# Another order of 26 block products: 60 left-tile additions on GpSimd, 6 on VectorE, three right sides added in PSUM

## The diff under test

The 26 products are the same in content and are taken in another order; a few of them go elsewhere in the list, so other neighbours share a carried sum, other right sums build on each other, and the tables of additions, slots and loads follow. The exception for step 25 (OTHER_ORDER) goes. VectorE makes six additions of left tiles instead of one, GpSimd 60 instead of 65, and three right sides instead of two are added by VectorE in PSUM. One of the two blocks kept in a first spill is 21 instead of 22.

```diff
 PRODUCTS = [
     ((43,), (31, 41), (31, 41)),
     ((43, -34), (32, 41), (42, -31)),
+    ((34,), (32, 42), (32, 42)),
+    ((14, 44, -34, -42), (42, -41), (42,)),
     ((13, 31), (11, -32), (31, -12)),
     ((31,), (32, -12), (-12, -32)),
-    ((23, 34, -31, -33), (32,), (-31, -32)),
-    ((13, 32, 43, -33), (31, -32), (-31,)),
-    ((34,), (32, 42), (32, 42)),
-    ((14, 44, -34, -42), (42, -41), (42,)),
-    ((23,), (21, 31), (21, 22, 31, 32)),
-    ((32, -23), (21, 31, -32), (22, 31, 32)),
-    ((32,), (22, 32, -21, -31), (22, 32)),
     ((14, -41), (12, 22, 42), (12, 22, -42)),
     ((14, 22, -21, -24, -32, -41), (22,), (22,)),
     ((14, -24, -41), (22, 42), (41, 42, -21, -22)),
     ((24, 44, -14, -43), (41,), (41, 42)),
     ((24, 42, -14), (22, 42, -41), (41, 42, -21)),
     ((42,), (21, 41, -22, -42), (41, -21)),
     ((41,), (11, 22, 42), (12, 41, -21)),
-    ((14,), (12, 22, 41), (11, 21, 42)),
-    ((22, 42, -12, -23), (21,), (21,)),
-    ((13,), (31, -11), (11, 31)),
+    ((11, 41, -12, -31), (12, -11), (12,)),
+    ((23,), (21, 31), (21, 22, 31, 32)),
+    ((32, -23), (21, 31, -32), (22, 31, 32)),
+    ((32,), (22, 32, -21, -31), (22, 32)),
+    ((23, 34, -31, -33), (32,), (-31, -32)),
+    ((13, 32, 43, -33), (31, -32), (-31,)),
     ((21, 41, -14), (12, 22), (11, 12, 21, 22)),
     ((11, 13, -21, -41), (11,), (11, 12)),
     ((12, -21, -41), (12, 22, -11), (11, 12, 21)),
     ((12,), (11, 21, -12, -22), (11, 21)),
-    ((11, 41, -12, -31), (12, -11), (12,)),
+    ((13,), (31, -11), (11, 31)),
+    ((14,), (12, 22, 41), (11, 21, 42)),
+    ((22, 42, -12, -23), (21,), (21,)),
 ]
...
-OTHER_ORDER = {
...
+GPSIMD_ADDS = {
+    5: [(2, 0)], 8: [(3, 0)], 14: [(6, 0), (6, 1), (6, 2)], 20: [(7, 0), (7, 1), (7, 2), (12, 0)], 22: [(13, 0)],
+    24: [(14, 0)], 32: [(14, 1), (14, 2), (14, 3), (15, 0), (15, 1), (15, 2), (15, 3)],
+    40: [(18, 0), (18, 1), (18, 2), (19, 0), (19, 1), (19, 2)], 42: [(20, 0)], 44: [(21, 0)],
+    56: [(26, 0), (26, 1), (26, 2), (27, 0), (27, 1), (27, 2)], 62: [(30, 0), (31, 0)], 64: [(34, 0)],
+    66: [(34, 1)], 76: [(34, 2), (35, 0), (35, 1), (35, 2), (36, 0), (36, 1), (36, 2), (37, 0), (37, 1), (37, 2)],
+    78: [(38, 0)], 84: [(39, 0), (40, 0), (40, 1)], 85: [(41, 0), (41, 1)], 86: [(42, 0)], 88: [(43, 0)],
+    104: [(50, 0), (50, 1), (50, 2)], 105: [(51, 0), (51, 1), (51, 2)],
 }
...
 VECTOR_ADDS = {
-    114: [(24, 3)],
+    30: [(8, 0)], 38: [(9, 0)], 92: [(20, 1)], 100: [(21, 1)], 182: [(38, 1)], 187: [(39, 1)],
 }
...
-SPILLED = (11, 22)
+SPILLED = (11, 21)
 FREED = (42, 32)
...
-R_BY_VECTOR = (5, 7)
+R_BY_VECTOR = (4, 13, 18)
...
-def split_of(t):
-
-    return OTHER_ORDER[t][1] if t in OTHER_ORDER else LEFTS[t // SP][2]
...
-        (r, b), _ = split_of(t)
+        (r, b), _ = LEFTS[t // SP][2]
         return TILE[SP * r + t % SP, b]
...
-            if t in OTHER_ORDER:
-                events = OTHER_ORDER[t][0].get(i, events)
...
-                    wait_left(act, split_of(t)[1], t % SP)
+                    wait_left(act, LEFTS[t // SP][2][1], t % SP)
```

More of the change, by code:

```diff
@@ L71 @@
      ((1, 34), ("added", 1, 0))),
-    (((13, (("split", 2),)), (31, (("added", 2, 0), ("split", 3)))),
-     (((2, 13), (2, 13), (2, 31), 1, (("landed", 2, 13), ("landed", 2, 31))),),
-     ((2, 13), ("added", 2, 0))),
-    ((),
-     (),
[L79 to L125, removed]
-    ((),
-     (),
-     ((12, 24), ("added", 12, 0))),
@@ L131 @@
[L131 to L140, removed]
+    (((34, (("split", 2), ("added", 3, 1))),),
+     (),
+     ((2, 34), ("landed", 2, 34))),
@@ new lines @@
+    (((14, (("split", 3),)), (44, (("added", 3, 0),)), (42, (("added", 3, 2),))),
+     (((3, 14), (3, 14), (3, 44), 1, (("landed", 3, 14), ("landed", 3, 44))),
+      ((3, 14), (3, 14), (2, 34), -1, (("added", 3, 0), ("landed", 2, 34))),
+      ((3, 14), (3, 14), (3, 42), -1, (("added", 3, 1), ("landed", 3, 42)))),
+     ((3, 14), ("added", 3, 2))),
+    (((13, (("split", 4),)), (31, (("added", 4, 0), ("split", 5)))),
+     (((4, 13), (4, 13), (4, 31), 1, (("landed", 4, 13), ("landed", 4, 31))),),
+     ((4, 13), ("added", 4, 0))),
@@ new lines @@
+    ((),
+     (),
+     ((4, 31), ("landed", 4, 31))),
+    (((14, (("split", 6), ("added", 7, 0))), (41, (("added", 6, 0),))),
+     (((6, 14), (6, 14), (6, 41), -1, (("landed", 6, 14), ("landed", 6, 41))),),
+     ((6, 14), ("added", 6, 0))),
+    (((24, (("split", 10),)), (22, (("split", 7),)), (21, (("added", 7, 1),)), (32, (("added", 7, 2),))),
+     (((7, 24), (6, 14), (7, 24), -1, (("added", 6, 0), ("landed", 7, 24))),
+      ((7, 22), (7, 22), (7, 21), -1, (("landed", 7, 22), ("landed", 7, 21))),
+      ((7, 22), (7, 22), (7, 32), -1, (("added", 7, 1), ("landed", 7, 32))),
+      ((7, 22), (7, 22), (7, 24), 1, (("added", 7, 2), ("added", 7, 0)))),
+     ((7, 22), ("added", 7, 3))),
@@ new lines @@
+    ((),
+     (),
+     ((7, 24), ("added", 7, 0))),
+    (((44, (("split", 9),)), (43, (("added", 9, 0),)), (41, (("added", 9, 2), ("added", 10, 1), ("split", 12)))),
+     (((9, 44), (9, 44), (9, 43), -1, (("landed", 9, 44), ("landed", 9, 43))),
+      ((9, 44), (9, 44), (7, 24), -1, (("added", 9, 0), ("added", 7, 0))),
+      ((9, 44), (9, 44), (9, 41), -1, (("added", 9, 1), ("landed", 9, 41)))),
+     ((9, 44), ("added", 9, 2))),
+    (((42, (("added", 10, 0), ("split", 11))),),
+     (((7, 24), (10, 42), (7, 24), -1, (("landed", 10, 42), ("added", 7, 3), ("split", 8), ("added", 9, 1))),
+      ((7, 24), (7, 24), (9, 41), -1, (("added", 10, 0), ("landed", 9, 41)))),
+     ((7, 24), ("added", 10, 1))),
@@ L142 @@
     ((),
      (),
-     ((15, 42), ("landed", 15, 42))),
+     ((10, 42), ("landed", 10, 42))),
     ((),
      (),
-     ((14, 41), ("landed", 14, 41))),
-    (((14, (("split", 18),)),),
-     (),
[L152 to L158, removed]
@@ L160 @@
-    (((13, (("split", 20),)),),
-     (),
[L162 to L172, removed]
@@ L174 @@
-    (((12, (("added", 23, 0), ("split", 24))),),
-     (((21, 21), (23, 12), (21, 21), -1, (("landed", 23, 12), ("added", 21, 1), ("added", 22, 1))),),
-     ((21, 21), ("added", 23, 0))),
-    ((),
-     (),
[L180 to L186, removed]
-]
@@ L189 @@
-OTHER_ORDER = {
[L190 to L193, removed]
-GPSIMD_ADDS = {
[8 rows of a table removed]
+     ((9, 41), ("landed", 9, 41))),
+    (((11, (("split", 13),)), (41, (("added", 13, 0),)), (12, (("added", 13, 1),)), (31, (("added", 13, 2),))),
+     (((13, 11), (13, 11), (13, 41), 1, (("landed", 13, 11), ("landed", 13, 41))),
+      ((13, 11), (13, 11), (13, 12), -1, (("added", 13, 0), ("landed", 13, 12))),
+      ((13, 11), (13, 11), (13, 31), -1, (("added", 13, 1), ("landed", 13, 31)))),
+     ((13, 11), ("added", 13, 2))),
@@ new lines @@
+    (((23, (("split", 14), ("added", 15, 0))),),
+     (),
+     ((14, 23), ("landed", 14, 23))),
+    (((32, (("split", 15),)),),
+     (((15, 32), (15, 32), (14, 23), -1, (("landed", 15, 32), ("landed", 14, 23))),),
+     ((15, 32), ("added", 15, 0))),
+    (((32, (("split", 16),)),),
+     (),
+     ((16, 32), ("landed", 16, 32))),
+    (((23, (("split", 17),)), (34, (("added", 17, 0),)), (31, (("added", 17, 1),)),
+      (33, (("added", 17, 2), ("added", 18, 2)))),
+     (((17, 23), (17, 23), (17, 34), 1, (("landed", 17, 23), ("landed", 17, 34))),
+      ((17, 23), (17, 23), (17, 31), -1, (("added", 17, 0), ("landed", 17, 31))),
+      ((17, 23), (17, 23), (17, 33), -1, (("added", 17, 1), ("landed", 17, 33)))),
+     ((17, 23), ("added", 17, 2))),
@@ new lines @@
+    (((13, (("split", 18),)), (32, (("added", 18, 0),)), (43, (("added", 18, 1),))),
+     (((18, 13), (18, 13), (18, 32), 1, (("landed", 18, 13), ("landed", 18, 32))),
+      ((18, 13), (18, 13), (18, 43), 1, (("added", 18, 0), ("landed", 18, 43))),
+      ((18, 13), (18, 13), (17, 33), -1, (("added", 18, 1), ("landed", 17, 33)))),
+     ((18, 13), ("added", 18, 2))),
+    (((21, (("split", 21),)), (41, (("added", 19, 0),)), (14, (("split", 19),))),
+     (((19, 21), (19, 21), (19, 41), 1, (("landed", 19, 21), ("landed", 19, 41))),
+      ((19, 14), (19, 21), (19, 14), -1, (("added", 19, 0), ("landed", 19, 14)))),
+     ((19, 14), ("added", 19, 1))),
@@ new lines @@
+    (((11, (("split", 20),)), (13, (("added", 20, 0),))),
+     (((20, 11), (20, 11), (20, 13), 1, (("landed", 20, 11), ("landed", 20, 13))),
+      ((20, 11), (20, 11), (19, 21), -1, (("added", 20, 0), ("added", 19, 0)))),
+     ((20, 11), ("added", 20, 1))),
+    (((12, (("added", 21, 0), ("split", 22))),),
+     (((19, 21), (21, 12), (19, 21), -1, (("landed", 21, 12), ("added", 19, 1), ("added", 20, 1))),),
+     ((19, 21), ("added", 21, 0))),
+    ((),
+     (),
+     ((21, 12), ("landed", 21, 12))),
@@ new lines @@
+    (((13, (("split", 23),)),),
+     (),
+     ((23, 13), ("landed", 23, 13))),
+    (((14, (("split", 24),)),),
+     (),
+     ((24, 14), ("landed", 24, 14))),
+    (((22, (("split", 25),)), (42, (("added", 25, 0),)), (12, (("added", 25, 1),)), (23, (("added", 25, 2),))),
```

(14 more changed lines are left out.)

## The computation

```python
def chebyshev(adj, x, order):                 # order = 3
    def step(carry, _):
        nxt = jnp.einsum('ij,bjc->bic', adj, carry)
        return (nxt, nxt)
    _, xs = lax.scan(step, x, None, length=order)
    return jnp.moveaxis(xs, 0, -1)

def kernel(x, adj, weight):                   # x (8, 2048, 128), adj (2048, 2048), weight (128, 128, 7), float32
    h = jnp.maximum(layernorm(x), 0.0)
    parts = [h[..., None], chebyshev(adj, h, 3), chebyshev(adj, h, 3)]
    return x + jnp.einsum('bnik,iok->bno', jnp.concatenate(parts, axis=3), weight)
```

## Baseline

| | value |
|---|---|
| time, median of 3 (lowest to highest) | 967.77 us (965.08 to 968.04) |
| the profiled execution's own time; its span | 966.15 us; 964.4 us |
| TensorE matmul busy (4272 matmuls) | 956.9 us, 99% of the span |
| VectorE busy | 781.0 us, 81% |
| ScalarE busy | 630.6 us, 65% |
| GpSimd busy | 616.6 us, 64% |
| GpSimd right additions, line 756, 128x512 | 280 of 1.31 to 1.39 us |
| GpSimd left additions, line 730, 128x1024 | 2.41 to 2.44 us each |
| VectorE right additions in PSUM, line 1135 | 8 of 0.69 us |
| share of the chain that ended last: PE, POOL, DMA, issue | 87%, 4%, 4%, 2% |

### One profiled run, no edit

How to read it: one execution, slowest core, us unless ns; L and a number is a source line. 1 busy time by engine, 2 the same in 40 slices (tenths; PEclk the granted TensorE clock), 3 DMA queues, 4 the chain that set the end, 5 groups by cost and what they waited for, 6 DMA issues and landing times.

```text
span 964.4 us, 13451 instructions
## 1 busy us (share of the span) xinstructions
PE 956.9 (99%) x4272; PEld 789.7 (82%) x4272; DVE 781.0 (81%) x1315; ACT 630.6 (65%) x1071; POOL 616.6 (64%) x418
## 2 busy tenths in 40 slices
PE   8999999999999999999999999999999999999998
PEld 7888888888888888788888888888888888888887
DVE  7889698878878887887779779887897678879875
ACT  6899887876777776656565555656555565655552
POOL 3344599989999989733566286666865472293340
PEclk9999999999999999999999999999999999999999
DMA  7999977847644775942343226656542324224433
GB/s 203 285 264 287 276 283 281 319 157 262 251 168 148 285 263 195 368 177 88 109 153 120 99 88 217 211 185 246 183 159 90 106 88 153 88 98 172 151 126 132
DMA packets 58023, 181.70 MB, mean 188 GB/s; under 512 B 5984, under 2 KB 6240, under 8 KB 55392
## 3 DMA queue, kind: packets, MB, share of 16 engines
q1 hardware_dynamic: 48736, 155.67, 48.2%
q10 hardware_dynamic: 9216, 25.17, 6.7%
HBM read 136.77 MB, written 44.04 MB: 187 GB/s over the span
## 4 chain that ended last, share of the span: by engine, by line
PE 87%; POOL 4%; DMA 4%; issue 2%; DVE 1%; ACT 1%; SPq 0%; POOLq 0%; ACTq 0%; DVEq 0%
PE ps_proj L888 26%; PE ps_proj L890 26%; PE ps_proj L889 26%; PE ps_proj L812 3%; PE ps_proj L810 3%; PE ps_proj L811 3%; POOL a_raw L730 2%; POOL r_sum L756 2%; DMA u_blocks<-panels 2%; PE ps_turn L793 1%; DMA a_raw<-panels 1%; DMA a_sums<-a_raw 1%; PE ps_proj L832 1%; DVE u_blocks L1163 0%; DMA u_blocks<-weight 0%
## 5 line engine op out<-in xcount | busy, mean ns | idle before, releaser
L888 PE MATMUL ps_proj<-r_ring,a_hi 128*128 128x512 f32 x1248 | 486.0, 389 | 1.2 <-DVE a_lo L1126 1.1
L889 PE MATMUL ps_proj<-r_ring,a_hi 128*128 128x512 f32 x1248 | 485.5, 389 | 0.0
L890 PE MATMUL ps_proj<-r_ring,a_lo 128*128 128x512 f32 x1248 | 485.5, 389 | 0.0
L1163 DVE TENSOR_TENSOR u_blocks<-u_blocks,ps_proj 128x512 f32<-128x512 f32 x468 | 307.2, 684 | 113.7 <-PE ps_proj L890 113.2
L966 ACT ACTIVATE a_hi<-a_raw 128x1024 fp32r<-128x1024 f32 x139 | 147.6, 1062 | 266.3 <-PE ps_proj L890 265.5
L756 POOL TENSOR_TENSOR r_sum<-u_blocks 128x512 f32<-128x512 f32 x172 | 236.6, 1394 | 106.8 <-ACT r_ring L1003 106.3
L888 PEld LDWEIGHTS ps_proj<-r_ring,a_hi 128*128 128x128 f32 x1248 | 234.2, 188 | 51.4 <-DVE a_lo L1126 1.9
L890 PEld LDWEIGHTS ps_proj<-r_ring,a_lo 128*128 128x128 f32 x1248 | 234.2, 188 | 49.0
L889 PEld LDWEIGHTS ps_proj<-r_ring,a_hi 128*128 128x128 f32 x1248 | 234.2, 188 | 48.4
L1141 DVE TENSOR_TENSOR r_ring<-ps_turn,r_ring 128x512 fp32r<-128x512 f32 x308 | 197.8, 682 | 4.5 <-ACT r_ring L1003 4.5
L1126 DVE TENSOR_TENSOR a_lo<-a_raw,a_hi 128x1024 fp32r<-128x1024 f32 x105 | 140.7, 1340 | 21.9 <-ACT a_hi L966 21.9
(11 more groups left out here) (56 smaller groups left out, 585.4 us busy)
## 6 DMA issues: line engine op xcount, KB each, us to landing
a_raw<-panels SPq DMA_DIRECT2D x98, 512.0 KB, 3.5
a_raw<-a_sums SPq DMA_DIRECT2D x64, 512.0 KB, 3.3
y_spill<-a_raw SPq DMA_DIRECT2D x32, 512.0 KB, 4.4
u_blocks<-y_spill SPq DMA_DIRECT2D x16, 1024.0 KB, 6.7
u_blocks<-panels SPq DMA_DIRECT2D x30, 512.0 KB, 5.5
a_sums<-a_raw ACTq DMA_DIRECT2D x22, 512.0 KB, 4.4
a_raw<-x_units SPq DMA_DIRECT2D x32, 256.0 KB, 3.8
out<-u_blocks ACTq DMA_DIRECT2D x32, 256.0 KB, 2.3
```

The source lines that it names most:

```text
L888: nc.tensor.matmul(bank, hi, u_lo, start=j == 0 and not more, stop=False, skip_group_check=more)
L889: nc.tensor.matmul(bank, hi, u_hi, start=False, stop=False, skip_group_check=more)
L890: last = nc.tensor.matmul(bank, lo, u_hi, start=False, stop=j == QB - 1, skip_group_check=more)
L1163: last = nc.vector.tensor_tensor(to, to, ps_hop[e % QB], ALU.add if into[b] > 0 else ALU.subtract)
```

## Expected

The prediction took TensorE to set the pace, with at most 1.2 us to give back. It added 2.0 us of stalls (about 1.5 and 0.5) and took off 1.2: 967.8 + 2.0 - 1.2 = 968.6 us, range 965.4 to 973.0.

## Timing with the edit

New time over old: 1.0067, so slower.

The changed kernel takes 972.56 us (median of six, 971.55 to 973.65); the kernel before took 966.49 us in the same comparison (965.08 to 968.04). The ratio is 1.0067 with a 95% interval of 1.0056 to 1.0077, so it is slower by 6.1 us. The profiled execution took 973.01 us, with a span of 971.2 us against 964.4 us before, which is 6.8 us more.

A forecast was written before the change was run, and what follows sets the result against it.

The forecast's parts named there:

- The bound: TensorE, from 392 to 670 us: busy for all 278.00 us, so the change can give back at most 1.2 us.
- The gain: TensorE's idle times of about 0.46 us around 240 and 0.72 us around 388: 1.2 us saved.
- The end: End of the kernel: 3.9 us stay, because the last product again writes one block only.
- the case that all old stalls go: VectorE's additions take 1.2 us each and the lighter GpSimd removes all old stalls: 966.5 us.
- The 12 gathers fewer: VectorE's gathered blocks fall from 39 to 38 per application: 12 gathers of 0.684 us or 8.2 us fewer.
- VectorE's additions: Left-tile additions on VectorE, one each in steps 6 and 7: 1.2 to 3.2 us per addition.
- The stall at step 8: VectorE's work in steps 6 and 7 lags 2.4 to 6.4 us, buffers absorb about 2: about 1.5 us stall.
- The stalls at steps 20 and 37: Steps 20 and 37: 0.5 us more of stall, beside that at step 8.
- The sum: Whole kernel: 968.6 us; chances 0.08 for faster by over 0.3%, 0.62 within 0.3%, 0.30 for slower.

## Review

### Why the time rose, and what the prediction had of it

The main cause is in the load queue at the end of the first hop, the first of the three applications of the matrix (steps 0 to 51). It accounts for 4.3 of the 6.1 us by which the time rose. The new order reads blocks 31 and 41 last in products 23 and 24 instead of 20 and 18. The 1 MB loads that overwrite them therefore go out at 363.2 and 374.1 us, right ahead of the tiles of the last two left sums. GpSimd then cannot begin the three additions of the last sum before 383.3 us, when the second of its tiles has landed; it ends them at 390.7 us (386.2 us in the kernel before), and TensorE stands still for 3.6 us. The next matmuls run at 0.43 us instead of 0.23 us, which costs 2.4 us more. With these two loads issued after the tiles and all else as changed, the kernel took 968.22 us instead of 972.56. With the queue's waits left in place and only the bytes moved it took 967.51 us, so the bytes are what delays the tiles. And the old order with the two loads and their waits at the late places took 973.98 us against 965.35 us without. Free buffers for the last tiles left the time where it was (972.32 us). Most of the rest of the rise is 2.3 us of stalls near 150 us: with the two loads moved and one GpSimd addition nearly removed ahead of them, these went too, and the kernel took 965.53 us against 966.23 us for the kernel before.

The landings show the place in the queue. In the changed kernel the 1 MB load issued at 363.23 us landed after 4.7 us, and the tile issued 0.4 us behind it after 5.6 us, while a tile issued at 371.23 us, with no such load just ahead, landed after 3.2 us. The Trainium skill, page "DMA: Bandwidth & Descriptors", section "Queues, rings and completion order", says that each DMA engine consumes the descriptors of a ring in order. The trace agrees: the load is there at 367.9 us and the first two tiles behind it at 369.2 and 370.5 us, in the order of their issue.

Point by point:

- The bound. The prediction took TensorE to be busy all the time but for 1.2 us, so that a gain could be no larger. Nothing measured speaks against it. With the loads moved and one GpSimd addition nearly removed, which leaves out a part of the result, the kernel was 0.7 us faster than before, and its interval still reaches no difference.
- The gain. The sum took off 1.2 us, the two stalls of the kernel before, as the relief of the lighter GpSimd: the old stall of 0.46 us near 240 us did go, but the one of 0.72 us near 388 us became one of 3.6 us. This is the step that failed. I read the 0.72 us as waiting for GpSimd's additions and so as something that less GpSimd work would end. GpSimd's last addition there was itself waiting for a tile that took 7.5 us to land, and after the change, with 1 MB ahead of each of the last two groups of tiles, all three additions of the last sum wait like that. I had not followed the loads of the next terms at all.
- The end. The 3.9 us of idle time that I counted there came from a window that runs 0.6 us beyond the span of 964.4 us; it is 3.3 us. No term of the sum used it. The time that I gave for the case that all old stalls go, 967.8 less 1.2 us, is 966.6 and not 966.5 us.
- The 12 gathers fewer. They came (456 recorded instead of 468, busy time 300.2 instead of 307.2 us) and gave nothing that shows: from 392 to 670 us TensorE had no gap before the change either.
- VectorE's additions. I allowed 1.2 to 3.2 us each, the upper end taken from the one that the kernel before made. The six took 1.22 to 2.30 us, 9.05 us in all or 1.5 us each.
- The stall at step 8. I expected 1.5 us from too much work on VectorE; 1.7 us were measured, after 0.6 us at step 7. The size was near, and the account half right. VectorE was as full as forecast: from 147.56 us until the right row of step 8 it has no pause. What the forecast left out is that it had been idle for 3.7 us just before, since GpSimd ends the six additions for steps 6 and 7 too late, and then had no slack to catch up. With 2.1 us of GpSimd work taken away, both stalls were gone with VectorE's work unchanged. Whether less work for VectorE would have ended them as well was not measured.
- The stalls at steps 20 and 37, 0.5 us by my estimate, did not come: TensorE is busy for 200.00 of the 200 us from 160 to 360 us.
- The sum. I had 968.6 us, a rise of 0.8 us, with 0.62 for no change beyond 0.3%; the measured rise is 6.1 us or 0.67%, the outcome that I gave 0.30. That 972.56 us still lies inside the range, near its upper end, is luck: the rise is mostly the stall and the slow matmuls at step 51, the last of the first hop, which no term of the sum held.

### What to carry to other kernels

When the order of work changes, look at who reads each buffer last: a bulk load that has to wait for that reader moves with it, and it can end up in the one queue just ahead of a small load that is urgent. Issue the urgent tiles first and let the bulk load, whose user is further off, follow. Where the bound engine idles only for a microsecond, follow the chain behind that stall back to its beginning before counting it as a gain: what ends it last may be a transfer.

### What the runs showed of the hardware

TensorE's granted clock fell to 0.50 (1.2 GHz of 2.4) after the stalls of 3.6, 3.1 and 5.2 us at step 51 in three kernels (the changed one, the one with free buffers, and the old order with the late loads), and stayed at 1.00 after those of 1.6 and 1.7 us. With free buffers, two of eight executions took 970.0 and 970.2 us at a mean clock of 1.000, so without such a fall, and the other six 972.0 to 973.5 us at 0.996 to 0.998. How long the stall was in those two is not known. The chain of the changed kernel has matmuls of 128x512 at two paces in a row, which is how a fall of the clock looks there.

```profile
398.66 0.43 PE ps_proj L875
399.09 0.37 PE ps_proj L876
399.46 0.23 PE ps_proj L874
```

The Trainium skill, "TensorE: Matmul & The Clock Gate", section "Wait — 56ns, not 53.3ns?", gives 426.7 ns from start to start at the lower level for 512 columns; the trace agrees with 0.43 us. In the changed kernel a stall of 3.6 us thus cost 6.0 us.

An addition on VectorE with both operands in SBUF is not of one length while GpSimd adds as well: the rows of the six in the changed kernel (minimum, median, maximum in ns) go from 1216 to 2296, and the one before took 3227.

```profile
L1102 DVE TENSOR_TENSOR a_raw<-a_raw,u_blocks x3: 1216/1453/1644, 155.5 to 221.0; 128x1024 f32<-128x1024 f32 x3
L1102 DVE TENSOR_TENSOR u_blocks<-a_raw,u_blocks x2: 1226/1761/2296, 311.2 to 317.1; 128x1024 f32<-128x1024 f32 x2
L1102 DVE TENSOR_TENSOR u_blocks<-u_blocks,a_raw x1: 1216/1216/1216, 142.0 to 142.0; 128x1024 f32<-128x1024 f32 x1
```

GpSimd's additions stretch as well. In the changed kernel its 128x1024 additions took 2.39 to 2.48 us but for one of 3.27 us, which began at 142.21 us while VectorE's addition of 142.01 to 143.23 us was running. In the kernel before, too, one took 3.22 us, beside VectorE's of 3.23 us (the 2.41 to 2.44 us on the table of that kernel are means of groups). No run here isolates what makes the difference.
